# GpSimd makes the masks of the head mixing between its copies of queries and keys

**Profile.** How to read it: one execution, slowest core, us unless ns; L and a number is a source line. 1 busy time by engine, 2 the same in 40 slices (tenths; PEclk the granted TensorE clock), 3 DMA queues, 4 the chain that set the end, 5 groups by cost and what they waited for, 6 DMA issues and landing times.

```text
span 2747.6 us, 58757 instructions
## 1 busy us (share of the span) xinstructions
PE 2374.9 (86%) x24102; PEld 1589.2 (58%) x24102; DVE 1697.9 (62%) x3980; ACT 1138.3 (41%) x1655; POOL 917.1 (33%) x1092
## 2 busy tenths in 40 slices
PE   5766899898699769999999999999977884897999
PEld 4633667677455445555555555555544663555776
DVE  3785444443587658888888878888655456663111
ACT  3034233232133316666666656666534240334333
POOL 0245222322477425444444444444221003320000
PEclk8589899998799859999999999999988886998999
DMA  3034213222110000000000000000000001000000
GB/s 127 1 108 170 76 48 92 60 60 67 31 36 29 8 1 2 5 5 2 5 2 5 2 5 5 2 5 2 2 1 1 1 1 62 2 2 1 1 8 9
DMA packets 71527, 71.91 MB, mean 26 GB/s; under 512 B 51040, under 2 KB 64480, under 8 KB 68832
## 3 DMA queue, kind: packets, MB, share of 16 engines
q1 hardware_dynamic: 68944, 66.36, 7.4%
q10 hardware_dynamic: 2320, 1.79, 0.2%
HBM read 43.90 MB, written 24.25 MB: 25 GB/s over the span
## 4 chain that ended last, share of the span: by engine, by line
PE 48%; DVE 13%; issue 2%; ACT 1%; POOL 1%; DMA 1%; POOLq 0%; SPq 0%; DVEq 0%; PEldq 0%; another core or an unknown queue 0%; ACTq 0%
PE turned L418 8%; PE values L433 7%; DVE negM L715 6%; PE pair L412 5%; PE pair L1636 4%; PE turned L1618 4%; PE misc L485 3%; PE misc L514 1%; PE turned L588 1%; DVE negM L786 1%; PE misc L466 1%; PE misc L522 1%; PE turned L1536 1%; DVE acc L761 1%; PE turned L1348 1%
## 5 line engine op out<-in xcount | busy, mean ns | idle before, releaser
L688 ACT ACTIVATE PX<-turned 128x1024 f32<-128x1024 f32 (+1 forms) x640 | 615.5, 1001 | 569.3 <-PE turned L418 340.7
L715 DVE TENSOR_REDUCE negM<-pair 128x2 bf16<-128x512 f32 x1024 | 668.8, 693 | 168.3 <-PE pair L412 154.3
L418 PE MATMUL turned<-qs,qk 32*128 32x256 f32 x4096 | 352.3, 402 | 21.1 <-ACT PX L688 15.3
L412 PE MATMUL pair<-kf_bf,qk_bf 32*128 32x256 bf16 x2048 | 324.1, 273 | 13.1 <-DVE negM L715 5.5
L418 PEld LDWEIGHTS turned<-qs,qk 32*128 32x128 f32 x4096 | 248.4, 185 | 77.8 <-issue 65.6
L433 PE MATMUL values<-PX,values_of_heads 128*32 128x256 f32 x4096 | 274.9, 386 | 0.2 <-ACT PX L688 0.2
L906 POOL TENSOR_SCALAR qs<-mix,keep 128x256 f32<-128x256 f32 x160 | 149.1, 941 | 341.5 <-PE turned L418 314.7
L925 POOL TENSOR_TENSOR qk_bf<-mix,head_mask 128x1024 bf16<-128x1024 f32 x80 | 154.2, 1928 | 198.8 <-ACT mix L697 131.6
L412 PEld LDWEIGHTS pair<-kf_bf,qk_bf 32*128 32x128 bf16 x2048 | 132.3, 93 | 142.4 <-DVE negM L715 113.1
L908 POOL TENSOR_SCALAR qk<-mix,head_mask,setup_sum 128x256 f32<-128x256 f32 x320 | 173.4, 555 | 0.0
L433 PEld LDWEIGHTS values<-PX,values_of_heads 128*32 128x32 f32 x4096 | 107.0, 109 | 94.1 <-issue 43.3
(11 more groups left out here) (472 smaller groups left out, 4372.4 us busy)
## 6 DMA issues: line engine op xcount, KB each, us to landing
values_of_heads<-relay_on SPq DMA_DIRECT2D x16, 576.0 KB, 4.4
relay_mixed<-mix SPq DMA_DIRECT2D x8, 640.0 KB, 3.0
PX<-relay_mixed SPq DMA_DIRECT2D x8, 640.0 KB, 4.3
relay_on<-late SPq DMA_DIRECT2D x4, 1152.0 KB, 5.2
relay_on<-mix SPq DMA_DIRECT2D x4, 1152.0 KB, 5.2
relay_v<-V64s SPq DMA_DIRECT2D x4, 1040.0 KB, 5.5
relay_v<-late SPq DMA_DIRECT2D x4, 1040.0 KB, 5.5
V64s<-relay_v SPq DMA_DIRECT2D x4, 1040.0 KB, 7.3
```

The source lines that it names most:

```text
L412: mm = pe.matmul(PAIR[:, r % 2, t * S:(t + 1) * S], qm_bf[v % 2][strip(r), ORDER[k], t * P:(t + 1) * P], kf_bf[v % 2][strip(r), :], start= ...
L418: mm = pe.matmul(bank[r][:, t * S:(t + 1) * S], km[u % 2][strip(r), ORDER[k], t * P:(t + 1) * P], qs[u % 2][strip(r), k // 2, :], start=t ...
L688: act.activation(PX[:, slot:slot + 2, 0:cols], ST[half][:, :, 0:cols], ACT.Exp, scale=8 ** -0.5).then_inc(done["ex_exped"], 1)
L715: dve.tensor_reduce(negM[:, k // 2, :, 32 * r + SHIFT_ROW[ORDER[k]]], PAIR[:, r % 2, :].rearrange("p (t s) -> p t s", t=NT), X_AXIS, ALU.m ...
```

**Starting point.**

- time, median of 3 runs: 2731.24 us (2719.75 to 2747.33)
- profiled execution, time and span: 2749.38 us, 2747.6 us
- PE busy: 2374.9 us (86%)
- VectorE (DVE) busy: 1697.9 us (62%)
- ScalarE (ACT) busy: 1138.3 us (41%)
- GpSimd (POOL) busy: 917.1 us (33%)
- mean granted TensorE clock: 0.909

**Task.**

```python
q = jnp.einsum('btc,hdc->bhtd', x, Wq)
k = jnp.einsum('btc,hdc->bhtd', x, Wk)
...
scores = jnp.einsum('bhid,bhjd->bhij', q * scale, k)
probs = jax.nn.softmax(scores, axis=-1)
attn = jnp.einsum('bhij,bhjd->bihd', probs, v)
gate_o = jnp.einsum('btc,hec->bthe', x, Wd)
_, sel_o = jax.lax.top_k(gate_o, K)
mask_o = jax.nn.one_hot(sel_o, E, dtype=x.dtype).sum(axis=3)
res = jnp.einsum('bthe,bthd,efd->bthf', mask_o, attn, Wo)
return res.sum(axis=2)
```

**Change tried.** The two instructions that write `block_mask`, with their waits, stand after the query copy and before the wait for the keys, and no longer after the key copy. Instructions, sizes, semaphores and their counts are the same.

```diff
         def heads_pool(pool, s):
-            if 0 <= s + 2 < 4 * B:
-                v = s + 2
-                one = c("ones")[:, 0:1].unsqueeze(2).broadcast_to([P, 2, S])
+            n2, g = 0 <= s + 2 < 4 * B, s - 7
+            v = s + 2
+            one = c("ones")[:, 0:1].unsqueeze(2).broadcast_to([P, 2, S])
+            if n2:
                 pool.wait_ge(done["cr_q_ready"], v + 1)
                 if some(4 * (v - 1)):
                     pool.wait_ge(done["ex_scored"], 4 * (v - 1))
                 pool.tensor_tensor(qk64_bf[v % 2][:, 0:2, :], qk64[v % 3][:, 0:2, :], one, ALU.mult)
-                pool.wait_ge(done["cr_k_ready"], v + 1)
-                pool.tensor_tensor(qk64_bf[v % 2][:, 2:4, :], qk64[v % 3][:, 2:4, :], one, ALU.mult).then_inc(done["ex_bf_ready"], 1)
-            g = s - 7
             if 0 <= g < 4 * B:
                 t = g % 4 // 2
                 if g % 2 == 0:
...
                                              masks[:, :, a, :].unsqueeze(2).broadcast_to([P, 8, 8, 4]),
                                              delta8[:, :].unsqueeze(1).unsqueeze(3).broadcast_to([P, 8, 8, 4]), ALU.mult)
                 ins.then_inc(done["l0f_maskblocks"], 1)
+            if n2:
+                pool.wait_ge(done["cr_k_ready"], v + 1)
+                pool.tensor_tensor(qk64_bf[v % 2][:, 2:4, :], qk64[v % 3][:, 2:4, :], one, ALU.mult).then_inc(done["ex_bf_ready"], 1)
```

**Estimate beforehand.** TensorE was taken to bound the attention stage (busy 11.72 of 12.63 us a step). A gain of 1 to 7 us, likeliest 4 us, from 2731.24 us gave 2727 us, range 2712 to 2743, with 0.88 for within 1%.

**Effect.** Faster: a run takes 0.58% less time than it did.

| | before | after |
|---|---|---|
| time, median of 17 runs | 2738.18 us (2719.75 to 2749.81) | 2721.82 us (2708.66 to 2732.68) |
| profiled execution, time and span | 2749.38 us, 2747.6 us | 2708.66 us, 2706.9 us |
| PE busy | 2374.9 us | 2343.2 us |
| GpSimd busy | 917.1 us | 914.0 us |
| mean granted TensorE clock | 0.909 | 0.924 |

The ratio is 0.9942, with a 95% interval of 0.9925 to 0.996. The change brings about 16 us by the medians (the interval allows 11 to 21 us); 4 us were forecast. PE busy time fell by 31.7 us in the profiled pair though TensorE does the same 24102 matmuls: the mean granted clock rose. The profiled pair lies at the far ends of the runs (2749.38 us, close to the longest of 17, and 2708.66 us, the shortest), so its difference of 40.7 us is more than the change brings.

The account below looks back on a forecast made before the run.

Parts of the forecast that it names:

- the clock taken for something apart: TensorE's clock in the attention steps: one step at 0.76 took 14.52 us, with no cause GpSimd's order would obviously touch.
- the masks fit into the hole ahead of the key copy: GpSimd, before the key copy: masks of 1.24 to 1.60 us fit its 3.32 us wait for ScalarE; key copy unmoved.
- the shift copy ends last: Ranking steps, ahead of L1013: VectorE's shift copy becomes the last wait; of 0.65 us idle only 0.1 us surely freed.
- the ranking (VectorE's choice of the best experts in two of four steps) gets quicker: VectorE in ranking steps: ranking may get quicker without the masks beside it, at most 0.5 us or so a step.
- The sure part: Ranking steps, wait ahead of L1013: 0.1 us of the 0.65 us idle is surely freed.
- steps without ranking: Attention steps in which VectorE does not rank: only the weight queue idles, 0.27 us.
- The way to end slower: Masks beside VectorE's maximum and normalization delay its release, or four more low-clock steps at about 3 us: about 2743 us.

**Why the prediction was right in direction and range, and wrong in size.**

**The main cause: TensorE's clock.** The kernel became faster by 16 us (2738.18 to 2721.82 us, ratio 0.9942 within 0.9925 to 0.996), and most of that is not the idle time saved but the clock that the idle time had cost. Take the 22 steps, of four heads each, in which attention and head mixing run side by side. In two traces of the kernel before, 8 and 8 of them had a mean granted clock below 1.00, each time with the fall in the wait for the masks or in the first 0.6 us of the 32 small products behind it (L1013); in two traces of the kernel after, 1 and 1 had. The 22 steps took 276.4 and 274.8 us before, 256.8 and 256.9 us after. With every step at full clock they would take 260.9 and 255.3 us by the durations of the steps that ran so. The mean gain of 18.7 us is thus 5.6 us of shorter steps and 13.1 us of clock. That is the division of the traces, which differ by 40.7 and 22.1 us as a whole and not by the 16 us of the medians; how the median run divides is not shown. With the order of GpSimd left as before, and only the wait filled by one useless matmul in two of four steps, the steps kept their lengths at full clock, 11.57 and 11.06 us, but only 1 of 22 was below 1.00, they took 262.7 us, and the kernel took 2717.67 us, 0.9916 of the kernel before (0.9888 to 0.9944). TensorE's idle time, and not chance or the length of the steps, makes the difference.

**The step that failed: the clock taken for something apart.** The prediction saw a step of 14.52 us at clock 0.76, called the clock the larger unknown, and wrote that it had no cause that the order of GpSimd would obviously touch. (It also set that step, which has ranking, against one of 11.06 us without; its like at full clock takes 11.58 us, so the low clock cost 2.9 us there and not 3.5 us.) The trace before already pointed to the cause: L1013 took 1.12 us where the clock was full and 1.45 to 1.93 us in every step with a low clock, in six of eight with the very wait ahead of it that the change shortens. One stretch had 1.00 up to the wait of 0.65 us and 0.50 from 0.6 us behind its end. Priced by the same trace, 8 low steps at about 1.9 us each (15.4 us in all) stood open, and some 15 us more could have been argued for. The Trainium skill, "TensorE: Matmul & The Clock Gate", section "A second HAM failure mode: psum-queue depth-cycling", tells of a kernel in which frequent short idle times between groups of matmuls let the clock go back and forth; the traces here agree, with idle times of 0.78 us and 0.65 us in a ranking step, some 2 us of matmuls between them. Steps with the output projection, where the second idle time (0.67 us) begins some 4 us behind the first, never had a low clock.

**Right: the masks fit into the hole ahead of the key copy.** They take 1.24 us there, GpSimd's wait for ScalarE behind them is 2.12 us in place of 3.32 us, and the key copy starts as late as before (4.36 us after the query copy in both kernels). In the 22 steps nobody waits for the masks any more, where the matmul queue had waited 7.0 us in 11 waits.

**Right: the shift copy ends last, and the ranking (VectorE's choice of the best experts in two of four steps) gets quicker.** The prediction said that VectorE's copy of the shift would release L1013, that only 0.1 us was sure, and that the rest, at most some 0.5 us a step, hung on the ranking running faster without the masks beside it. The last ranking instruction went from 0.75 to 0.42 us, the shift copy came 0.33 us sooner, and ranking steps shrank from 11.58 to 11.13 or 11.24 us. The sure part was smaller than said: the copy ended at 549.05 and the masks at 549.11 us, so the masks held L1013 for at most 0.06 us longer. With the masks early but products of their shape left beside the ranking, that instruction took 0.82 us, ranking steps took 11.53 or 11.64 us, and the kernel 2738.04 us (ratio 0.9984, 0.9963 to 1.0005): most of the gain was lost though TensorE waited for no mask. With the signal behind those products too, it took 2745.08 us (ratio 1.0024, 1.0004 to 1.0043). The Trainium skill, "SBUF — State Buffer", section "Who interferes with whom", says that a VectorE instruction with two inputs in SBUF contends with a GpSimd instruction that reads SBUF; the 0.75 against 0.42 us agree with it.

**Slightly off: steps without ranking.** The prediction counted no gain there, since only the weight queue stood still, for 0.27 us. They shrank by 0.20 us (11.06 to 10.86 us), 1.2 us over six such steps. The sum of all idle time saved, 5.6 us in 22 steps, lies within the forecast 1 to 7 us; it was taken for the whole gain.

**The way to end slower did not come.** The prediction feared that the masks at their new place would slow VectorE's maxima and normalization. They hardly meet: in one ranking step of the kernel after the maxima end at 526.87 us, the masks run from 526.92 to 528.16 us, and VectorE's next work starts at 528.69 us. A maximum took 693 ns in both kernels, the normalization 424 ns. And the clock moved the other way.

**Luck in the number.** The forecast of 2727 us is 5 us from the measured 2721.82 us although its gain of 4 us was a quarter of the real one: it started from 2731.24 us, the median of three runs, and the median of 17 runs of the kernel before was 2738.18 us.

**Open.** Behind the 22 steps, attention ends and the last heads are mixed. That stretch took 57.0 and 55.5 us in the traces before and 48.3 us in both after, at a mean clock of 0.79 and 0.82 against 0.96, so some 8 us more of clock lie outside the 22 steps. With the wait filled it took 48.4 us, but 46.9 us (clock 1.00) also in the kernel that signals the masks behind late products, so that the change causes this part is not shown. Filling the wait came out no slower than the change itself (0.9916 against 0.9942 and 0.9924), though by the steps it should be 5 to 6 us slower; the intervals overlap, and the clock in the other stages differs from execution to execution. The one low step that is left was the seventh in both traces after; why that one falls was not tried.

**What to carry to other kernels.**

Where TensorE bounds a stage, compare the same instruction at full and at low clock through the whole trace, and see what it stood behind each time: if the clock falls at one wait again and again, price that wait with the low clock it brings (here 13.1 us of clock on top of 5.6 us of idle time). When a GpSimd operation is moved off a wait, look also at what VectorE does beside its old and its new place. Filling the wait with one useless matmul shows cheaply whether a gain is clock.

**What the runs showed of the hardware that was not expected.**

- In steps with an idle time of 0.78 us and one of about 0.65 us some 2 us behind it, TensorE's clock fell from 1.00 to 0.50 in 6 and 7 of 11 (two traces). With 0.10 to 0.31 us in place of the second it fell in 1 of 11 (both traces), and with the second filled by a matmul in none of 11.
- Added, useless work on TensorE made the kernel 0.84% faster (interval 0.56 to 1.12%).
- The last ranking instruction of VectorE (128x256 fp32) and GpSimd's masks beside it both grew: from 0.42 to 0.75 us, and the pair of masks from 1.24 to 1.60 us.
